# A state-space scan, two expert layers and an attention layer: the causal mask moved to VectorE, the skip term to TensorE, and three moves at the layers' borders

## The chip, the cores and the metric

The kernel runs on one core of a Trainium2 chip. A core has five engines with queues of their own: TensorE (PE in the profile; its weight loads are shown apart as PEld), VectorE (DVE), ScalarE (ACT), GpSimd (POOL) and SyncE (SP), which here only issues transfers. The engines meet at semaphores. Working memory is SBUF, with 128 partitions; the products of TensorE land in PSUM. The metric is the device time of one execution in microseconds (us), the median of several. Less is better.

## The reference, cut to what matters

The input is 4 sequences of 1024 tokens with 128 features. Four layers follow, each added to its input: a state-space layer (Mamba-2 style), a mixture of experts, attention, and the same mixture of experts again. The change touches the first layer and the front of both expert layers.

```python
x = x + mamba(layernorm(x));  x = x + ffn(layernorm(x))
x = x + attention(layernorm(x));  x = x + ffn(layernorm(x))
# mamba
h = h * exp(dt * A) + dt * x[t] * B[t]      # a scan over the tokens, 4 heads of 64, state 128
y = C[t] . h + D * x[t]                     # D is one number a head: the skip term
y = y * silu(z);  y = y * rsqrt(mean(y * y) + eps) * norm_w;  out = y @ W_out.T
# ffn
ys = geglu(x @ Ws1 + bs1) @ Ws2 + bs2       # the shared part, for every token
top2 of x @ Wr + br, w = softmax(top2 / 1.5)   # two weights, their sum is 1
yE = geglu(x @ We1[e] + be1[e]) @ We2[e] + be2[e]
out = ys + sum of w * yE over the two experts
```

## The kernel before

The 4096 tokens are 32 tiles of 128. The scan (`mamba_scan`) works in units of 128 tokens of one sequence, 4 sequences by 8 chunks, 32 units in all. Inside a unit the recurrence is written as products. For each head a 128 by 128 matrix of decays is needed, zero where the source token lies behind the target. The order of work on each engine is written out by hand: `step(unit)` names the stages of one step and how many units ahead or behind each of them is, and a loop runs the steps.

For one unit the stages are these. GpSimd multiplies a triangle of ones with the decay rates (`segments`, L642). TensorE sums them up to exponents in `pD` (`decays`, L367), and adds with a second product (L368, `far` times the identity, in bf16) -1e30 where the source lies behind the target, so that ScalarE's `exp` (L461) gives zero there. TensorE turns the convolved inputs into rows and makes the products of B and C, called G, beside them in `pT` (`front`, L359, L360); ScalarE copies the rows out (L455). VectorE multiplies the decays with G to `M` (`scores`, L548). GpSimd scales the rows of x in three forms at once: by dt, by the weight into the state, and by D (`scaled`, L667). TensorE makes the unit's output `pY` from `M` and from the state, and the state's increment `pS` (`back`, L379, L380, L383). VectorE adds the parts (`from_state` L557, `output` L576) and brings the state `H` forward (`next_state`, L567). GpSimd adds the D part (L651) and gates (L655). TensorE turns the result and projects it (`outputs`, L397, L402); ScalarE copies, squares and sums. Between these stages run the input projection (`in_proj`, L348) and the convolution of a later item: ScalarE's L438 and L440, and three operations of VectorE (L538). Every fourth step ScalarE has four `silu` more (L448), with two loads of function tables.

The expert layer begins with `ffn_route`. In 4 rounds of 8 tiles VectorE adds the residual (L1037 after the scan, L1034 after the attention), takes moments (L1043) and merges them (L103 to L110, L1051, L1053: the last is the `shift`), ScalarE takes the root between (L967) and writes the normalised rows `h` (L976), TensorE turns them (L875), ScalarE copies the turned rows out (`h_copy`, L981), TensorE makes the router's logits (L883), and VectorE adds their bias (`biased_logits`, L1058). Before the change ScalarE copies the turned rows of a round only after the root of the next round. When the logits of the first 24 tiles are there, VectorE chooses the experts (`choose`, from L1074 on), in a long chain that ends with the tables of rows to gather. GpSimd sets up two tables first (L832, L833) and then adds the bias `bs2` of the shared part to the residual rows, 4 tiles at a time, each when its rows are normalised (L837). SyncE stores `h` and then loads the experts' weights; the last load of them is `be2`, copied to all 128 partitions. After the route `ffn_experts` runs 76 tiles of rows through their experts.

The functions are entered one after another, and all engines meet between two of them.

Of the kernel before, what the change touches and what calls it, by code (L numbers as in the profile page):

```python
# [17 lines left out]
P = 128  # L18
# [12 lines left out]
XS_FORMS = 3  # L31
# [83 lines left out]
def mamba_inputs(nc, sh, args):  # L115

    X, hT, zs = sh.X, sh.hT, sh.zs
    with ExitStack() as ctx:
# [25 lines left out]
        z_ready = sem("z_ready")  # L144
# [43 lines left out]
        def _(act):  # L188
# [4 lines left out]
            for n in range(STEPS + 1):  # L193
# [3 lines left out]
                if n >= 1:  # L197
                    for half in range(2):
                        first = (n - 1) * GROUP + half * (GROUP // 2)
                        act.wait_ge(zdt_psum, 2 * n - 1 + half)  # L200
                        nc.scalar.activation(zs[:, first:first + GROUP // 2, :], pZ[half][:, :, 0:D_INNER], ACT.Silu).then_inc(z_ready, 1)
# [30 lines left out]
def mamba_scan(nc, sh, args):  # L232
    X, hT, zs = sh.X, sh.hT, sh.zs
    with ExitStack() as ctx:
# [8 lines left out]
        far = sb("far", [P, P], BF16)  # L243
        M = sb("M", [P, 2, SSM_HEADS, P])
        xf = sb("xf", [P, 2, XS_FORMS, SSM_HEADS, HEADDIM])
        xdt, xw, xD = xf[:, :, 0], xf[:, :, 1], xf[:, :, 2]
# [3 lines left out]
        y3 = sb("y3", [P, 2, SSM_HEADS, HEADDIM])  # L250
# [4 lines left out]
        ssq = sh.ssq  # L255
# [16 lines left out]
        far_ready = sem("far_ready")  # L272
# [18 lines left out]
        y3_ready = sem("y3_ready")  # L291
# [5 lines left out]
        proj_ready = sem("proj_ready")  # L297
        cumulated = [p[:, 0:TILES * SSM_HEADS] for p in pT] + [pD[:, 0, :]]
# [43 lines left out]
        def _(pe):  # L342
# [20 lines left out]
            def decays(unit):  # L363
                q, k = index(unit), unit[1] % 2
                pe.wait_ge(ma_ready, q + 1)
                pe.wait_ge(decay_ready, q)
                nc.tensor.matmul(pD[:], sh.gt[:], ma[:, k, :, :], start=True, stop=False)  # L367
                nc.tensor.matmul(pD[:], sh.ident_bf[:], far[:].unsqueeze(1).broadcast_to([P, SSM_HEADS, P]), start=False,  # L368
                                 stop=True).then_inc(decay_psum, 1)

            def back(unit):
# [8 lines left out]
                nc.tensor.matmul(pY[:, 1, :, :], xs[s][:, 3, b, :], H[:, b, :, :], start=True,  # L380
                                 stop=True).then_inc(y_psum, 1)
# [39 lines left out]
            pe.wait_ge(far_ready, 2)  # L421
# [3 lines left out]
            pe.wait_ge(wn_ready, 2)  # L425
# [4 lines left out]
        def _(act):  # L430
            def pre_copy(item):
# [3 lines left out]
                if odd:  # L435
                    act.wait_ge(hist_clear, 1)
                    nc.scalar.copy(pre[:, m, :, 0:HIST], pX[m % 2][:, :, P - HIST:])
# [79 lines left out]
            act.wait_ge(ssq_ready, CHUNKS)  # L517
# [4 lines left out]
        def _(dve):  # L522
# [19 lines left out]
            def scores(unit):  # L542
                q, k = index(unit), unit[1] % 2
                dve.wait_ge(front_psum, q + 1)
                dve.wait_ge(xB_ready, q + 1)
                dve.wait_ge(decay_ready, q + 1)
# [25 lines left out]
            def output(unit):  # L572
                q, k = index(unit), unit[1] % 2
                dve.wait_ge(y1_ready, q + 1)
                dve.wait_ge(y3_ready, less(q, 1))
# [1784 lines left out]
```

## Time and profile before

| What | us |
|---|---|
| median of 3 runs (1359.11 to 1360.83) | 1360.8 |
| the profiled execution | 1361.48 |
| its span, first to last instruction | 1359.7 |
| scan, from 37.1 to 223.0 in the span | 186 |
| route of the first expert layer, up to the choice, 223.5 to 263.3 | 40 |
| route of the second expert layer, up to the choice, 1046.0 to 1079.3 | 33 |

A row of the timeline has the start in the span, the time that the instructions took from the first start to the last end, the engine, the line of the kernel, the operation and its tiles, and how many instructions are in it (x4). In brackets stands the idle time of the engine just before, and who ended it. Two instructions of one engine overlap a little, so the step from one start to the next is shorter than the duration. A product of float32 data is one instruction in the program and two records in the trace. "Clock" is the clock that TensorE was granted, as a share of full speed.

### The profile page before, as it was taken

What the parts mean: (1) busy time and instruction counts of PE and PEld (TensorE: products, weight loads), DVE (VectorE), ACT (ScalarE), POOL (GpSimd) and SP (SyncE); (2) the same over time, 40 slices, a digit from 0 to 9 for tenths busy, and PEclk for the clock granted to TensorE, in tenths of its full rate; (3) what the DMA queues carried; (4) which work ended last, traced back from release to release, by engine and by line L of the source; (5) the groups of instructions that cost most, each with busy time, mean ns of one, the idle gap of its engine ahead of it and who ended that gap; (6) DMA issues with size and microseconds to landing.
All of it is one profiled execution on the core that took longest, in us unless ns stands there. A gap on an engine that the chain in (4) does not pass through costs nothing. (4 is left out here: it accounts for less than half of the span.)

```text
span 1359.7 us, 34258 instructions
## 1 busy us (share of the span) xinstructions
PE 1132.5 (83%) x9746; PEld 793.5 (58%) x9747; DVE 973.6 (72%) x2254; ACT 856.7 (63%) x2054; POOL 587.5 (43%) x662
## 2 busy tenths in 40 slices
PE   5799994677999994556998998989998687999991
PEld 4367773557999992222333433333334657999991
DVE  4688865685666665759898997979971685666666
ACT  4788883435666663541887887868887534666660
POOL 0277774235777771102222222222222235777771
PEclk9699997588999996665999998989999787999996
DMA  4000000341111113852112111211200351111116
GB/s 118 1 2 0 0 2 16 124 156 36 50 52 50 50 50 116 235 163 62 27 28 51 27 28 37 41 28 29 48 5 2 119 177 32 50 52 50 50 53 193
DMA packets 80997, 81.96 MB, mean 60 GB/s; under 512 B 15890, under 2 KB 65682, under 8 KB 80886
## 3 DMA queue, kind: packets, MB, share of 16 engines
q1 hardware_dynamic: 66422, 56.92, 15.0%
q0 software_dynamic: 10240, 21.52, 5.5%
q10 hardware_dynamic: 4224, 2.10, 0.5%
q8 instruction: 63, 1.03, 0.3%
q14 instruction: 48, 0.39, 0.1%
HBM read 51.20 MB, written 29.23 MB: 59 GB/s over the span
## 5 line engine op out<-in xcount | busy, mean ns | idle before, releaser
L2133 DVE TENSOR_REDUCE ag_cand<-ag_pM 128x8 f32<-128x1024 f32 (+2 forms) x288 | 339.0, 1220 | 33.9 <-PE ag_pM L1952 19.7
L2089 ACT ACTIVATE ag_Pt<-ag_pS 128x512 f32<-128x512 f32 x576 | 309.5, 601 | 83.5 <-PE ag_pS L1978 77.4
L1978 PE MATMUL ag_pS<-a_q,a_k 51*128 51x512 bf16 (+3 forms) x768 | 189.2, 338 | 10.1 <-issue 9.0
L1952 PE MATMUL ag_pM<-a_k,a_q 48*128 48x128 bf16 (+3 forms) x1152 | 174.9, 292 | 16.2 <-DVE ag_cand L2133 10.8
L2018 PE MATMUL ag_pO<-ag_Pt,a_vg 128*32 128x256 f32 (+2 forms) x2304 | 181.0, 397 | 0.4 <-POOL ag_Pt L1907 0.4
L1907 POOL TENSOR_SCALAR_AFFINE_SELECT ag_Pt<-ag_Pt 128x512 f32<-128x512 f32 (+1 forms) x96 | 75.6, 789 | 230.6 <-ACT ag_Pt L2089 229.3
L707 POOL DMA_INDIRECT f_xg<-h_rows,f_source x152 | 147.7, 971 | 62.5 <-issue 44.5
L1978 PEld LDWEIGHTS ag_pS<-a_q,a_k 51*128 51x128 bf16 x768 | 56.7, 95 | 139.1 <-ACT ag_Pt L2089 113.3
L1410 DVE SCALAR_TENSOR_TENSOR f2e_act_r<-f2e_pA,f2e_w,f2e_gl 128x128 f32<-128x128 f32 x228 | 66.0, 345 | 36.4 <-ACT f2e_gl L1364 35.3
L1410 DVE SCALAR_TENSOR_TENSOR f1e_act_r<-f1e_pA,f1e_w,f1e_gl 128x128 f32<-128x128 f32 x228 | 65.9, 345 | 34.4 <-ACT f1e_gl L1364 34.3
L1276 POOL DMA_INDIRECT results<-f2e_yb,f_row x76 | 75.9, 999 | 32.2 <-issue 21.7
L1276 POOL DMA_INDIRECT results<-f1e_yb,f_row x76 | 75.6, 994 | 31.1 <-issue 21.7
L1952 PEld LDWEIGHTS ag_pM<-a_k,a_q 48*128 48x128 bf16 x1152 | 65.4, 98 | 39.6 <-DVE ag_cand L2133 29.5
L2018 PEld LDWEIGHTS ag_pO<-ag_Pt,a_vg 128*32 128x32 f32 x2304 | 48.5, 109 | 66.8 <-issue 42.3
L1325 PE MATMUL f2e_pY<-f_We,f2e_act_r 128*128 x456 | 65.2, 279 | 4.2 <-issue 2.7
L1325 PE MATMUL f1e_pY<-f_We,f1e_act_r 128*128 x456 | 65.2, 279 | 4.1 <-issue 2.1
L1364 ACT ACTIVATE f2e_gl<-f2e_pG,f2e_w 128x128 f32<-128x128 f32 x228 | 66.6, 362 | 1.7 <-PE f2e_pG L1298 1.5
L1364 ACT ACTIVATE f1e_gl<-f1e_pG,f1e_w 128x128 f32<-128x128 f32 x228 | 66.7, 362 | 1.6 <-PE f1e_pG L1298 1.5
L1298 PE MATMUL f2e_pG<-f2e_xT,f2e_w 128*128 128x128 f32 x456 | 64.8, 279 | 0.0
L1298 PE MATMUL f2e_pA<-f2e_xT,f2e_w 128*128 128x128 f32 x456 | 64.3, 278 | 0.0
L1298 PE MATMUL f1e_pG<-f1e_xT,f1e_w 128*128 128x128 f32 x456 | 64.0, 277 | 0.0
L1298 PE MATMUL f1e_pA<-f1e_xT,f1e_w 128*128 128x128 f32 x456 | 64.0, 277 | 0.0
(347 smaller groups left out, 2544.6 us busy)
## 6 DMA issues: line engine op xcount, KB each, us to landing
f_W<-in_We SPq DMA_DIRECT2D x8, 1152.0 KB, 11.1
qk_parts<-a_part SPq DMA_DIRECT2D x16, 384.0 KB, 3.2
a_q<-qk_parts SPq DMA_DIRECT2D x28, 192.0 KB, 3.7
a_k<-qk_parts SPq DMA_DIRECT2D x28, 192.0 KB, 4.6
f_We<-in_We SPq DMA_DIRECT2D x8, 576.0 KB, 12.7
all_big<-results SPq DMA_DIRECT2D x16, 256.0 KB, 3.2
qk_parts<-a_part SPq DMA_DIRECT2D x16, 256.0 KB, 3.5
f2e_back<-results SPq DMA_DIRECT2D x16, 256.0 KB, 5.6
```

Source lines behind the costliest of these rows:

```text
L707: nc.gpsimd.indirect_dma_start(sh.xg[j % UNROLL][:], None, sh.h_dram, bass.IndirectOffsetOnAxis(ap=sh.source[:, j:j + 1], axis=0)).then_in ...
L1276: nc.gpsimd.indirect_dma_start(sh.results, bass.IndirectOffsetOnAxis(ap=sh.row[:, j:j + 1], axis=0), yb[j % 2][:], None).then_inc(y_out[j ...
L1298: t = nc.tensor.matmul(p[:, k, :], w1[u][:, m * P:(m + 1) * P], xT[s][:], start=True, stop=True)
L1325: t = nc.tensor.matmul(pY[:, 0:D], act_r[s][:, k, :], sh.We2[:, ds(e, 1), k, :].rearrange("p a d -> p (a d)"), start=(k == 0), stop=(k == ...
L1364: t = nc.scalar.activation(gl[s][:, k, :], pG[s][:, k, :], ACT.Gelu, bias=w[:, BE1 + k:BE1 + k + 1])
L1410: t = nc.vector.scalar_tensor_tensor(act_r[s][:, k, :], pA[s][:, k, :], w[:, BE1 + KR + k:BE1 + KR + k + 1], gl[s][:, k, :], ALU.add, ALU. ...
L1907: nc.gpsimd.affine_select(diag, diag, pattern, ALU.is_ge, zero, base=0, channel_multiplier=-1).then_inc(masked, 1)
L1952: t = nc.tensor.matmul(pM[p][:, r, at * P:(at + count) * P], q[s][rows, j, qt * P:(qt + 1) * P], k[s][rows, j, first * P:(first + count) * ...
L1978: return nc.tensor.matmul(out[:, at * P:at * P + n], k[s][lanes, j, kt * P:(kt + 1) * P], q[s][lanes, j, tiles.start * P:tiles.stop * P], ...
L2018: t = nc.tensor.matmul(pO[32 * h:32 * h + 32, cols[0] * P:cols[1] * P], vg[s][:, key, h, :], src[:, at * P:at * P + n], start=first, stop= ...
L2089: nc.scalar.activation(Pt[u % UNIT_SLOTS][:, r, :], pS[slot][:], ACT.Exp, scale=SCALE).then_inc(s_taken, 1)
L2133: nc.vector.tensor_reduce(out, src, AX, ALU.max).then_inc(m_taken, 1)
```

## The change

In the scan, the second product of `decays` with `far` goes. VectorE masks G in place in PSUM (`causal`), and then makes `M` from it. A table `skip` holds the identity's columns times D; two products of the convolved x with it open the accumulation of `pY`, so GpSimd's addition of the D part goes and its scaling has two forms in place of three. The root of the mean square (`rms`) is taken at the end of the scan, where it stood at the start of the first route. In the route, ScalarE copies the turned rows of a round right after it has written them. The bias `bs2` is no longer added to the residual rows: as a token's two expert weights sum to 1, GpSimd adds it once to the 12 rows of `be2`, whose load SyncE now issues first.

```diff
 def decays(unit):  # TensorE
-    nc.tensor.matmul(pD[:], sh.gt[:], ma[:, k, :, :], start=True, stop=False)
-    nc.tensor.matmul(pD[:], sh.ident_bf[:], far[:].unsqueeze(1).broadcast_to([P, SSM_HEADS, P]), start=False,
-                     stop=True).then_inc(decay_psum, 1)
+    nc.tensor.matmul(pD[:], sh.gt[:], ma[:, k, :, :], start=True, stop=True).then_inc(decay_psum, 1)
 def back(unit):
+    for m in range(2):
+        nc.tensor.matmul(pY[:, 0, 2 * m:2 * m + 2, :], xs[s][:, m, b, :], skip[:, m, :, :], start=(m == 0), stop=False,
+                         skip_group_check=True)
     for h in range(SSM_HEADS):
-        nc.tensor.matmul(pY[:, 0, h, :], M[:, k, h, :], xdt[:, k, h, :], start=True, stop=True)
+        nc.tensor.matmul(pY[:, 0, h, :], M[:, k, h, :], xdt[:, k, h, :], start=False, stop=False,
+                         skip_group_check=True)
...
+def causal(unit):  # VectorE
+    dve.wait_ge(front_psum, q + 1)
+    dve.wait_ge(xB_ready, q + 1)
+    G = pT[k][:, 3 * P:4 * P]
+    nc.vector.tensor_tensor(G, G, sh.le[:], ALU.mult).then_inc(g_ready, 1)
 def scores(unit):
-    dve.wait_ge(front_psum, q + 1)
-    dve.wait_ge(xB_ready, q + 1)
+    dve.wait_ge(g_ready, q + 1)
...
-nc.vector.tensor_scalar(far[:], sh.gt[:], -FAR, None, ALU.mult).then_inc(far_ready, 1)
-nc.vector.tensor_copy(sh.coef[:, :, 2, :], sh.Dskip[:].unsqueeze(1).broadcast_to(per_head)).then_inc(sp_dve, 1)
+nc.vector.tensor_tensor(skip[:, m, :, :], sh.ident[:].rearrange("p (h e) -> p h e", h=2),
+                        spread(sh.Dskip[:, 2 * m:2 * m + 2], HEADDIM), ALU.mult).then_inc(wn_ready, 1)
...
 def gated(unit):  # GpSimd
-    nc.gpsimd.tensor_tensor(y3[:, k, :, :], y2[:, k, :, :], xD[:, k, :, :], ALU.add).then_inc(y3_ready, 1)
...
 # ffn_route, SyncE
+sp.dma_start(sh.W1[:, :, BE2:], args["be2"].partition_broadcast(P)).then_inc(be2_in, 16)
...
-sp.dma_start(sh.W1[:, :, BE2:], args["be2"].partition_broadcast(P)).then_inc(sh.experts_in, 16)
 # GpSimd
-for n in range(STEPS):
-    pool.wait_ge(h_ready, n * GROUP + GROUP)
-    x = X[:, n * GROUP:(n + 1) * GROUP, :]
-    nc.gpsimd.tensor_tensor(x, x, bs2[:].unsqueeze(1).broadcast_to([P, GROUP, D]), ALU.add).then_inc(biased, 1)
+pool.wait_ge(be2_in, 16)
+be2 = sh.W1[:, :, BE2:]
+nc.gpsimd.tensor_tensor(be2, be2, bs2[:].unsqueeze(1).broadcast_to([P, EXPERTS, D]), ALU.add).then_inc(nos_ready, 1)
 # ScalarE
 for q in range(ROUNDS):
     deviations(q)
-    if q >= 1:
-        both(h_copy, q - 1)
     both(normalised, q)
+    both(h_copy, q)
```

TensorE's queue in the scan, one step of the steady part, before (`m_pT` are the turned rows and G, `m_pX` the input projection, `m_pY` the output, `m_pS` the state's increment, `m_pD` the exponents):

```order
L359 MATMUL m_pT<-all_ident,m_xs 128x128 x3
L360 MATMUL m_pT<-m_xs 128x128
L348 MATMUL m_pX<-m_hT,m_W_inT 128x512
L379 MATMUL m_pY<-m_xf,m_M 128x64 x4
L380 MATMUL m_pY<-m_H,m_xs 128x256
L383 MATMUL m_pS<-m_xf,m_xB 128x256
L367 MATMUL m_pD<-m_ma,all_gt 128x512
L368 MATMUL m_pD<-m_far,all_ident_bf 128x512
```

And the same step now:

```order
L357 MATMUL m_pT<-all_ident,m_xs 128x128 x3
L358 MATMUL m_pT<-m_xs 128x128
L346 MATMUL m_pX<-m_hT,m_W_inT 128x512
L375 MATMUL m_pY<-m_skip,m_xs 128x128 x2
L378 MATMUL m_pY<-m_xf,m_M 128x64 x4
L380 MATMUL m_pY<-m_H,m_xs 128x256
L383 MATMUL m_pS<-m_xf,m_xB 128x256
L365 MATMUL m_pD<-m_ma,all_gt 128x512
```

The bf16 product at the end of the step is gone, and two float32 products stand in front of `m_pY`.

ScalarE's queue at the border between the scan and the first route, and in its first rounds, before (`all_ssq` are the sums of squares, `f_hT` the turned rows, x2 and x8 the two groups of 4 tiles in a round):

```order
L484 COPY all_big<-m_pO 128x128 x2
L234 UNCONDITIONAL_BRANCH
L956 UNCONDITIONAL_BRANCH
L985 ACT_TABLE_LOAD
L985 ACTIVATE f1r_rms<-all_ssq 128x32
L967 ACTIVATE f1r_std<-f1r_var,all_eps 128x8
L976 ACTIVATE f1r_h<-all_X,f1r_shift,f1r_rstd 128x128 x8
L967 ACTIVATE f1r_std<-f1r_var,all_eps 128x8
L981 COPY f_hT<-f1r_pT 128x512 x2
L976 ACTIVATE f1r_h<-all_X,f1r_shift,f1r_rstd 128x128 x8
```

The same place now:

```order
L483 COPY all_big<-m_pO 128x128 x2
L517 ACT_TABLE_LOAD
L517 ACTIVATE all_rms<-all_ssq 128x32
L233 UNCONDITIONAL_BRANCH
L961 UNCONDITIONAL_BRANCH
L972 ACTIVATE f1r_std<-f1r_var,all_eps 128x8
L981 ACTIVATE f1r_h<-all_X,f1r_shift,f1r_rstd 128x128 x8
L986 COPY f_hT<-f1r_pT 128x512 x2
L972 ACTIVATE f1r_std<-f1r_var,all_eps 128x8
L981 ACTIVATE f1r_h<-all_X,f1r_shift,f1r_rstd 128x128 x8
```

The table load and the root moved ahead of the branch that ends the scan, and the two copies of the turned rows moved ahead of the next round's root. In the queue of the second route the copies stand at the same place, with two copies of the attention's rows behind them in its first two rounds.

## Rows read from the trace of the kernel before

**Rows 1.** Busy by stretch: us; PE, PEld, DVE, ACT, POOL (instructions); clock; DMA share, GB/s.

```profile
120.00:135.00 15.00, 15.00 (x86) 11.18 (x85) 12.76 (x33) 12.38 (x31) 13.04 (x15) 1.00 0.00 0
223.50:263.30 39.80, 16.87 (x74) 15.27 (x75) 25.79 (x105) 17.99 (x44) 11.39 (x10) 0.50 0.15 47
```

**Rows 2.** Timeline of TensorE in the scan (columns as told above).

```profile
77.59 0.38 PE L368 MATMUL m_pD<-m_far,all_ident_bf 128*128 128x512 bf16 x1
...
128.09 0.38 PE L368 MATMUL m_pD<-m_far,all_ident_bf 128*128 128x512 bf16 x1
128.31 0.38 PE L397 MATMUL m_pO<-all_ident,m_y 128*128 128x128 f32 x2
128.52 0.61 PE L402 MATMUL m_pO<-m_Wn,m_yT 128*128 128x128 f32 x4
128.97 0.49 PE L359 MATMUL m_pT<-all_ident,m_xs 128*128 128x128 f32 x3
...
133.00 0.38 PE L368 MATMUL m_pD<-m_far,all_ident_bf 128*128 128x512 bf16 x1
...
178.64 0.38 PE L368 MATMUL m_pD<-m_far,all_ident_bf 128*128 128x512 bf16 x1
```

**Rows 3.** Timeline of VectorE: a 128x128 product, and a step of the scan.

```profile
37.12 0.29 DVE L592 TENSOR_TENSOR m_dtx<-m_dtx,m_dt_bias 128x128 f32<-128x128 f32 x1 [7.93 <-PEq L118]
...
132.02 0.42 DVE L557 TENSOR_TENSOR m_y<-m_pY,m_exp_cum 128x256 f32<-128x256 f32 x1 [0.81 <-PE m_pY L380]
```

**Rows 4.** Timeline of the scan: where ScalarE or GpSimd is late.

```profile
117.13 0.69 DVE L548 TENSOR_TENSOR m_M<-m_decay,m_pT 128x512 f32<-128x512 f32 x1 [1.24 <-ACT m_decay L461]
...
214.13 1.08 PE L379 MATMUL m_pY<-m_xf,m_M 128*128 128x64 f32 x8 [0.82 <-POOL m_xf L667]
```

**Rows 5.** Timeline at the border between the scan and the first route.

```profile
222.71 0.27 ACT L484 COPY all_big<-m_pO 128x128 f32<-128x128 f32 x1 [0.86 <-PE m_pO L402]
223.48 1.28 ACT L985 ACT_TABLE_LOAD   x1 [0.51 <-PEq L234]
...
223.85 1.89 POOL L833 COPY f1r_place_nos<-all_place_no_bf 128x2048 bf16<-128x2048 bf16 x1
...
225.43 1.24 DVE L1037 SCALAR_TENSOR_TENSOR all_X<-all_big,f1r_rms,all_X 128x128 f32<-128x128 f32 x4
```

**Rows 6.** Timeline of the first route.

```profile
230.97 0.17 DVE L1053 SCALAR_TENSOR_TENSOR f1r_shift<-f1r_mean,f1r_rstd 128x8 f32<-128x8 f32 x1
...
231.17 3.19 ACT L976 ACTIVATE f1r_h<-all_X,f1r_shift,f1r_rstd 128x128 f32<-128x128 f32 x8 [0.47 <-DVE f1r_shift L1053]
...
232.87 1.12 PE L875 MATMUL f1r_pT<-all_ident,f1r_h 128*128 128x128 f32 x4 [10.20 <-ACT f1r_h L976]
...
233.01 3.11 DVE L1037 SCALAR_TENSOR_TENSOR all_X<-all_big,f1r_rms,all_X 128x128 f32<-128x128 f32 x4
...
234.44 1.26 POOL L837 TENSOR_TENSOR all_X<-all_X,all_bs 128x512 f32<-128x512 f32 x1 [0.28 <-ACT f1r_h L976]
...
238.73 3.59 PE L883 MATMUL f1r_pY<-all_Wr,f_hT 128*128 128x12 f32 x16 [3.20 <-ACT f_hT L981]
...
240.65 0.21 DVE L1058 TENSOR_TENSOR f1r_L<-f1r_pY,all_br 128x48 f32<-128x48 f32 x1 [2.01 <-PE f1r_pY L883]
...
263.30 0.45 DVE L1074 TENSOR_REDUCE f1r_top<-f1r_L 128x24 f32<-128x288 f32 x1
```

**Rows 7.** Timeline of the second route, VectorE around the start of the choice.

```profile
1076.83 0.17 DVE L1053 SCALAR_TENSOR_TENSOR f2r_shift<-f2r_mean,f2r_rstd 128x8 f32<-128x8 f32 x1
...
1079.32 0.45 DVE L1074 TENSOR_REDUCE f2r_top<-f2r_L 128x24 f32<-128x288 f32 x1
...
1080.75 1.51 DVE L1076 TENSOR_TENSOR f2r_T<-f2r_T,all_rev 128x288 f32<-128x288 f32 x1
```

**Rows 8.** Transfers of the first route: issue, KB, us to landing.

```profile
h_rows<-f1r_h SPq DMA_DIRECT2D x8, 256.0 KB, 2.3
```

**Rows 9.** Busy by stretch, as Rows 1, while the last weights arrive.

```profile
285.00:286.00 1.00, 0.00 (x0) 0.00 (x0) 1.00 (x1) 0.00 (x0) 0.00 (x0) 1.00 1.19 284
```

More of the change, by code:

```diff
@@ L30 @@
 HIST = TAPS - 1
-XS_FORMS = 3
+XS_FORMS = 2
 class Shared:
@@ L200, in _ @@
                         act.wait_ge(zdt_psum, 2 * n - 1 + half)
-                        nc.scalar.activation(zs[:, first:first + GROUP // 2, :], pZ[half][:, :, 0:D_INNER], ACT.Silu).then_inc(z_ready, 1)
+                        nc.scalar.activation(zs[:, first:first + GROUP // 2, :], pZ[half][:, :, 0:D_INNER], ACT.Silu)
                         nc.scalar.copy(dtx[:, first:first + GROUP // 2, :],
@@ L242, in mamba_scan @@
         xB = sb("xB", [P, NB, D_INNER + D_STATE])
-        far = sb("far", [P, P], BF16)
         M = sb("M", [P, 2, SSM_HEADS, P])
         xf = sb("xf", [P, 2, XS_FORMS, SSM_HEADS, HEADDIM])
-        xdt, xw, xD = xf[:, :, 0], xf[:, :, 1], xf[:, :, 2]
+        xdt, xw = xf[:, :, 0], xf[:, :, 1]
+        skip = sb("skip", [P, 2, 2, HEADDIM])
         H = sb("H", [P, NB, SSM_HEADS, HEADDIM])
@@ L424, in _ @@
             front((0, 0, 0))
[L425 removed]
+            pe.wait_ge(wn_ready, 4)
             steps(pe, step)
@@ L540, in tap @@
                 return stage
-            def scores(unit):
+            def causal(unit):
                 q, k = index(unit), unit[1] % 2
@@ L545, in scores @@
                 dve.wait_ge(xB_ready, q + 1)
+                G = pT[k][:, 3 * P:4 * P]
+                nc.vector.tensor_tensor(G, G, sh.le[:], ALU.mult).then_inc(g_ready, 1)
+            def scores(unit):
+                q, k = index(unit), unit[1] % 2
+                dve.wait_ge(g_ready, q + 1)
                 dve.wait_ge(decay_ready, q + 1)
@@ L574, in output @@
                 dve.wait_ge(y1_ready, q + 1)
-                dve.wait_ge(y3_ready, less(q, 1))
+                dve.wait_ge(y4_ready, less(q, 1))
                 nc.vector.tensor_tensor(y2[:, k, :, :], y1[:, k, :, :], pY[:, 0, :, :], ALU.add).then_inc(y2_ready, 1)
@@ L579, in step @@
                 item = ITEMS_AHEAD - 1
-                for stage, d in ((tap(1), item), (scores, 0), (tap(2), item), (from_state, -BACK), (tap(3), item),
+                for stage, d in ((tap(1), item), (causal, 0), (scores, 0), (tap(2), item), (from_state, -BACK), (tap(3), item),
                                  (output, -BACK), (next_state, -BACK)):
@@ L632, in _ @@
             steps(dve, step)
+            dve.wait_ge(ssq_ready, CHUNKS)
+            nc.vector.tensor_scalar(ssq[:], ssq[:], 1.0 / D_INNER, EPS, ALU.mult, ALU.add).then_inc(rms_step, 1)
+            dve.wait_ge(rms_step, 2)
+            nc.vector.reciprocal(rms[:], rms[:]).then_inc(rms_step, 1)
+            dve.wait_ge(rms_step, 3)
         @block.gpsimd
@@ L665, in scaled @@
                 pool.wait_ge(state_psum, less(q, 1))
-                pool.wait_ge(y3_ready, less(q, 1))
                 nc.gpsimd.tensor_tensor(xf[:, k, :, :, :], x, spread(form.rearrange("p a f h -> p (a f) h"), HEADDIM),
@@ L981, in h_copy @@
                 nc.scalar.copy(hT[:, n * GROUP * P:(n + 1) * GROUP * P], pT[n % 2][:]).then_inc(hT_ready, 1)
-            if not AFTER_ATTENTION:
-                act.wait_ge(rms_done, 1)
-                nc.scalar.activation(rms[:], sh.ssq[:].rearrange("p b c -> p (b c)"), ACT.Sqrt).then_inc(rms_done, 1)
             if AFTER_ATTENTION:
@@ L990, in _ @@
                 deviations(q)
-                if q >= 1:
-                    both(h_copy, q - 1)
                 both(normalised, q)
+                both(h_copy, q)
                 if AFTER_ATTENTION and q + 2 < ROUNDS:
                     both(comb_copy, q + 2)
-            both(h_copy, ROUNDS - 1)
             def gelu(n):
@@ L1059, in biased_logits @@
                                         br[:].unsqueeze(1).broadcast_to([P, GROUP, EXPERTS]), ALU.add).then_inc(logits_ready, 1)
-            if not AFTER_ATTENTION:
-                nc.vector.tensor_scalar(sh.ssq[:], sh.ssq[:], 1.0 / D_INNER, EPS, ALU.mult, ALU.add).then_inc(rms_done, 1)
-                dve.wait_ge(rms_done, 2)
-                nc.vector.reciprocal(rms[:], rms[:]).then_inc(rms_done, 1)
-                dve.wait_ge(rms_done, 3)
             def choose(first, last):
```

41 lines of the change are left out of this document (18 added, 23 removed).

## The prediction

> **What bounds the kernel now.** I read the table of busy time by stretch first, for who is full where, then the timeline of the engine that is, then the others' timelines for waits that end at it. In the steady scan TensorE runs without a gap (15.00 us of 15.00 us) at clock 1.00, while VectorE works 12.76 us, ScalarE 12.38 us and GpSimd 13.04 us [rows 1]. The reader is to see how evenly the records follow each other: a step from one `far` product to the next is 133.00 − 128.09 = 4.91 us [rows 2]. From 77.59 to 178.64 us there are 20 steps, 101.05 us [rows 2]; 20 × 4.91 = 98.2, so 2.85 us are stalls of TensorE behind late inputs.
>
> In the first route the picture turns: every engine idles most of the time, TensorE is at clock 0.50, and VectorE is the busiest with 25.79 us of 39.80 [rows 1]. VectorE's timeline shows the chain: it waits 2.01 us for the logits (`f1r_pY`) before it goes to the next round; these wait for the copy of the turned rows, which ScalarE makes only behind the next round's root (TensorE waits 3.20 us for `f_hT`) [rows 6]. Three such rounds stand between the first `shift` and the choice.
>
> **The scan, part by part.** *TensorE.* The `far` product takes 128.31 − 128.09 = 0.22 us of issue and goes. The two `skip` products are four records of 128x128 in float32; four such records (L402) hold the engine 128.97 − 128.52 = 0.45 us [rows 2]. Net +0.23, so a step is 5.14 us where TensorE alone sets it, and 20 of them need 102.8 us against 101.05. I let the 2.85 us of stalls vanish, because they come from ScalarE and GpSimd being late by some tenths of a microsecond a step, and each of these now has 0.23 us more: **+1.75**. For the 12 units outside, where TensorE is not full, 12 × 0.23 = 2.8 is the full price; GpSimd's late `m_xf`, 0.82 us [rows 4], goes with its lighter load, and I take about as much again for the other waits there: **+1**. Together **+2.7**. Below, all of the outer 12 are hidden and their waits are gained, −1; above, every unit pays and no stall goes, 32 × 0.23 = +7.4.
>
> *GpSimd* loses one of its three scaled forms and the D addition. It is not the bound, so I count nothing except through the stalls above.
>
> *VectorE* gets the mask, 128x128 with one operand in PSUM. No row shows it. A 128x128 product in SBUF takes 0.29 us, one from PSUM with twice the columns 0.42 [rows 3], with four times 0.69 [rows 4]. I take 0.3, near the row with its own columns. The step holds VectorE for 4.91 − 0.81 = 4.10 us, since it waits 0.81 in it [rows 3]; with the mask 4.4, below TensorE's 5.14. So the cost lies beside TensorE, and would decide only above 5.14 − 4.10 = 1.04 us. In the chain decays, `M`, `pY` it stands ahead of the decays' arrival: VectorE waits up to 1.24 us for `m_decay` [rows 4], and G is ready with the turned rows.
>
> *End of the scan.* The last copy ends at 222.98, the table load begins at 223.48 behind the meeting of the engines, and the first residual starts at 225.43, 1.95 us later [rows 5]. The load and the root now stand before the meeting, which still takes its 0.5: 222.98 + 1.95 + 0.5 = 225.43. Order alone changed, **0**. What it moves is GpSimd: its 1.89 us copy of `place_nos` ran while VectorE waited [rows 5], and now begins beside the first residuals.
>
> **The first route.** Count from the first residual, T0 = 225.43. Before, the choice starts at 263.30, 37.9 later [rows 5, 6].
>
> *Locks.* Two additions of `bs2`, 1.26 us each, lie beside the four residuals at 233.01, and these take 3.11 us where the same four take 1.24 undisturbed [rows 5, 6]: 1.87 lost of 2.52, 74%. VectorE's operation with two SBUF inputs stands still for most of a GpSimd operation that reads SBUF. The additions go (they are spread over the rounds), and two other things come early. `place_nos`: 0.74 × 1.89 = 1.4. The new addition to `be2`, 1536 columns, is three times the 512 of 1.26 us, 3.8 us or a little less: 3.6. It waits for `be2`, 768 KB; at 284 GB/s [rows 9] that is 2.7 us, and a transfer of 256 KB took 2.3 us to land [rows 8], of which 0.9 is bytes, so 1.4 fixed. The load lands about 4 us after the route's start, in the middle of the first residuals, and the lock is 0.74 × 3.6 = 2.7. Sum 4.1; bounds 0 (both fall beside one-input operations) and 5.5 (all of both).
>
> The Trainium skill (SBUF — State Buffer, Who interferes with whom) says that a VectorE instruction with two SBUF inputs contends with a GpSimd instruction that reads SBUF, and that the loser stands still for the whole instruction; it speaks against joining eight short additions into a long one on VectorE's path. The trace has 74%, not all [rows 5, 6]. By the rule whole, the locks are 1.4 longer here and 0.9 in the second route, and the sum would come to 1357, inside the forecast's own range below.
>
> *Rounds.* From T0 to the first `shift` is 5.7 us [rows 5, 6], so now 9.8. From a `shift` to its logits: 3.2 for the rows of `h`, 1.1 for the turning of the last four tiles, 3.6 for 16 records of logits at half clock [rows 6], about 0.5 for copy and starts: 8.4. VectorE's own round without locks is 5.7, so the second `shift` is done (15.5) before the first logits (18.2): it still waits, but 2.7 us instead of a copy behind a root behind a locked round. The third `shift` is at 18.2 + 5.7 = 23.9, its logits 8.0 later (the first group's bias is added meanwhile), the choice at 32.3: 5.6 earlier than 37.9: **−5.6**. Bounds: −4.2 with locks over the whole of both operations, −9.7 without locks; TensorE at full clock would give 1.8 more for the last logits.
>
> **The second route.** The last `shift` ends at 1077.00, the choice starts at 1079.32 [rows 7]; these 2.3 us were the wait for two logits. They come earlier now; 0.4 for the two additions of bias stays: −1.9. The product at 1080.75 takes 1.51 us, where a pass over the same 288 columns takes 0.45 [rows 7]; I put the excess on the last addition of `bs2`, which goes: −1.06. In the first three rounds the freed waits for logits stand against the lock by `be2` (2.7; `place_nos` ends before the first residual, as that waits for TensorE) and ScalarE's new order, in which copies come ahead of roots; I take these as equal. **−3.0**; bounds 0 and −5.7.
>
> **Sum.** Profiled execution 1361.48 + 2.7 − 5.6 − 3.0 = 1355.6. Its median over three runs was 0.68 lower, so 1354.9: **1355**. The rest (logit adds, experts, attention) keeps its work; the gathers start with the choice and shift with it.
>
> **Rivals.**
>
> *The locks do not bite.* `be2` lands, or `place_nos` runs, beside moments and small operations with one input in SBUF. For it: VectorE's round is half such operations. Against it: residuals locked 1.87 of 2.52 [rows 6]. Then the first route gains 9.7 and the second 5.7: 1361.48 + 2.7 − 15.4 − 0.68 = **1348**.
>
> *The scan pays in full.* TensorE's waits follow the `silu` burst and stay as long as they are. For it: TensorE is full [rows 1]. Against it: ScalarE gets 0.23 a step more. Price 7.4 in place of 2.7: **1359.7**.
>
> *VectorE becomes the scan's bound: slower.* The mask reads and writes PSUM in place and the `scores` behind it must see its result; if operation and wait hold the engine over 1.04 us, VectorE's step passes 5.14. At 1.5 us it is 5.6, and 28 steps (the 32 without the ends) × 0.46 = 13 instead of 2.7: **1365**. Against it: 256 columns from PSUM in 0.42 [rows 3].
>
> *The early copy buys nothing.* The logits at half clock remain what VectorE waits for, and the round is as long as before; −2 and −1 remain: 1361.48 + 2.7 − 3 − 0.68 = **1360.5**. For it: clock 0.50 in all of the route [rows 1].
>
> **How the numbers follow.** Forecast 0.50 (its own range 1351 to 1358), no locks 0.22, scan in full 0.14, VectorE's bound 0.07, no gain from the copy 0.07. The range leaves out the mask's rival, and a tail below 1347 and between the others: 1347 to 1361. A difference under 0.2%, 2.7 us, is about what a measurement of this kernel cannot tell from no change. Faster (under 1358.1): 0.22 and most of 0.50, plus a little of the full scan, 0.74. Same: the rest of the forecast, most of the full scan and of the copy, 0.17. Slower (over 1363.5): the mask, and a little of unknown, 0.09.
>
> **What would show it.** In the scan: TensorE without gaps and a step of 5.14 us; 5.4 or more with gaps ahead of `pY` would mean the mask. VectorE's mask at 0.3 us and still a wait ahead of `from_state`. In the first route: the addition to `be2` beside residuals that take 3 us and more in place of 1.24, the first `shift` 9.8 us after the first residual, two later ones 8 and 6 apart, the choice at 32. If the first `shift` is at 6 to 7, the locks were overrated; if the choice is at 36, the copies were not what was waited for. In the second: the choice within half a microsecond of the last `shift`. A longer gather or expert stage behind an unchanged amount of work would make the prediction wrong in a place that it does not look at.

## The result, and the profile after

The changed kernel takes 1349.14 us (median of 5 runs, 1348.38 to 1353.45), the kernel before 1360.17 us beside it: a ratio of 0.9926, 95% interval 0.9910 to 0.9943. The forecast was 1355, its range 1347 to 1361. The time lies inside that range, 6 us below the forecast, but below the 1351 to 1358 that the prediction gave the forecast itself, and next to the 1348 of one of its rivals. The profiled execution took 1350.63 us with a span of 1348.9 us, 10.8 less than the 1359.7 us before. Read from the timelines, stage by stage:

| Stage (us, profiled execution) | before | after | difference | forecast |
|---|---|---|---|---|
| start to the first residual | 225.43 | 228.29 | +2.86 | +2.7 |
| first route, to the choice | 37.87 | 30.64 | −7.23 | −5.6 |
| choice, to the first slot numbers | 17.72 | 17.91 | +0.19 | 0 |
| experts, to the first residual of attention | 238.81 | 238.77 | −0.04 | 0 |
| attention's first stage, to the first score product | 90.24 | 87.58 | −2.66 | 0 |
| rest of attention | 438.42 | 438.68 | +0.26 | 0 |
| second route, to the choice | 30.83 | 27.40 | −3.43 | −1.9 |
| choice, to the first slot numbers | 19.85 | 19.65 | −0.20 | −1.1 |
| rest | 260.53 | 259.98 | −0.55 | 0 |

The table of busy time by stretch, for the steady scan and the first route [rows 1]:

```profile
120.00:135.00 15.00, 15.00 (x92) 11.68 (x91) 13.56 (x36) 12.05 (x31) 8.73 (x11) 1.00 0.00 0
228.30:259.00 30.70, 16.46 (x74) 15.25 (x75) 24.70 (x103) 15.90 (x40) 5.50 (x3) 0.50 0.26 78
```

TensorE is full as before, GpSimd fell from 13.04 to 8.73 us, and VectorE rose from 12.76 to 13.56 us. The route has the same half clock. TensorE's timeline over one step of the scan, the counterpart of [rows 2] (L375 are the two skip products):

```profile
129.29 0.38 PE L397 MATMUL m_pO<-all_ident,m_y 128*128 128x128 f32 x2
...
131.37 0.61 PE L375 MATMUL m_pY<-m_skip,m_xs 128*128 128x128 f32 x4
131.81 1.00 PE L378 MATMUL m_pY<-m_xf,m_M 128*128 128x64 f32 x8
...
134.43 0.38 PE L397 MATMUL m_pO<-all_ident,m_y 128*128 128x128 f32 x2
```

The step is 134.43 − 129.29 = 5.14 us, and the skip products hold the engine 131.81 − 131.37 = 0.44. VectorE's mask in the same kernel, and its wait ahead of the output [rows 3]:

```profile
131.06 0.29 DVE L547 TENSOR_TENSOR m_pT<-m_pT,all_le 128x128 f32<-128x128 f32 x1
...
133.45 0.42 DVE L563 TENSOR_TENSOR m_y<-m_pY,m_exp_cum 128x256 f32<-128x256 f32 x1 [0.71 <-PE m_pY L380]
```

The mask takes 0.29 us in PSUM and VectorE still waits 0.71 us for TensorE. The timeline of the first route, VectorE and GpSimd [rows 5, 6] (L838 is the copy of `place_nos`, L841 the addition to `be2`):

```profile
228.29 2.77 DVE L1036 SCALAR_TENSOR_TENSOR all_X<-all_big,all_rms,all_X 128x128 f32<-128x128 f32 x4 [0.55 <-PEq L233]
228.62 2.03 POOL L838 COPY f1r_place_nos<-all_place_no_bf 128x2048 bf16<-128x2048 bf16 x1
233.00 3.15 POOL L841 TENSOR_TENSOR f_W<-f_W,all_bs 128x1536 f32<-128x1536 f32 x1 [2.35 <-DMA f_W<-in_be]
233.94 2.24 DVE L103 TENSOR_TENSOR f1r_mean<-f1r_stats 128x8 f32<-128x8 f32 x1
...
237.43 0.17 DVE L1052 SCALAR_TENSOR_TENSOR f1r_shift<-f1r_mean,f1r_rstd 128x8 f32<-128x8 f32 x1
...
245.24 0.21 DVE L1057 TENSOR_TENSOR f1r_L<-f1r_pY,all_br 128x48 f32<-128x48 f32 x1 [1.50 <-PE f1r_pY L888]
...
250.81 0.17 DVE L1052 SCALAR_TENSOR_TENSOR f1r_shift<-f1r_mean,f1r_rstd 128x8 f32<-128x8 f32 x1
...
258.68 0.21 DVE L1057 TENSOR_TENSOR f1r_L<-f1r_pY,all_br 128x48 f32<-128x48 f32 x1 [1.50 <-PE f1r_pY L888]
258.93 0.45 DVE L1068 TENSOR_REDUCE f1r_top<-f1r_L 128x24 f32<-128x288 f32 x1
```

Both locks are there (a lock is the time that a VectorE operation stands still beside one of GpSimd). Four residuals take 2.77 us in place of 1.24 [rows 5]. A merge operation of 8 columns, otherwise 0.17 us, takes 2.24: it starts 0.94 us after the addition to `be2` and ends at 236.18, with that addition (233.00 + 3.15 = 236.15). The second route, VectorE and GpSimd [rows 7]:

```profile
1043.84 3.19 POOL L841 TENSOR_TENSOR f_W<-f_W,all_bs 128x1536 f32<-128x1536 f32 x1 [2.25 <-DMA f_W<-in_be]
1044.99 2.06 DVE L103 TENSOR_TENSOR f2r_mean<-f2r_stats 128x8 f32<-128x8 f32 x1
...
1068.73 0.17 DVE L1052 SCALAR_TENSOR_TENSOR f2r_shift<-f2r_mean,f2r_rstd 128x8 f32<-128x8 f32 x1
...
1069.27 0.45 DVE L1068 TENSOR_REDUCE f2r_top<-f2r_L 128x24 f32<-128x288 f32 x1
...
1070.25 0.46 DVE L1070 TENSOR_TENSOR f2r_T<-f2r_T,all_rev 128x288 f32<-128x288 f32 x1
...
1076.61 0.21 DVE L1057 TENSOR_TENSOR f2r_L<-f2r_pY,all_br 128x48 f32<-128x48 f32 x1 [1.36 <-PE f2r_pY L888]
```

The choice now starts 0.37 us after the last `shift` in place of 2.32. The product that took 1.51 us beside an addition of `bs2` takes 0.46. A new wait stands behind it: 1.36 us for the logits of the last tiles.

One stage became shorter that the change does not touch. TensorE's timeline in attention's first stage, the turning of the rows, before:

```profile
547.41 1.12 PE L1695 MATMUL aq_pT<-all_ident,aq_h 128*128 128x128 f32 x4 [3.53 <-ACT aq_h L1676]
557.91 1.12 PE L1695 MATMUL aq_pT<-all_ident,aq_h 128*128 128x128 f32 x4 [3.60 <-ACT aq_h L1676]
```

and after:

```profile
542.87 0.76 PE L1688 MATMUL aq_pT<-all_ident,aq_h 128*128 128x128 f32 x4 [3.25 <-ACT aq_h L1669]
553.01 0.66 PE L1688 MATMUL aq_pT<-all_ident,aq_h 128*128 128x128 f32 x4 [3.14 <-ACT aq_h L1669]
```

A step was 557.91 − 547.41 = 10.50 us and is 10.14. The same four products take 1.12 us where the clock granted is half, 0.66 where it is full. In both kernels the clock changes between 0.50 and 1.00 (1.2 and 2.4 GHz) inside each step; what differs is whether the full part reaches the turning. Before, it is at 1.00 from about 554 to 557 us and at 0.50 again when the turning starts at 557.91; after, it is at 1.00 from about 550.4 us on and still there at 553.01.

### The profile page after: what moved, and what is told of

Same layout as the page of the kernel before. It is cut to its first block and busy times, and to the rows that moved or that the text cites. A ratio compares the mean times of both kernels' runs of the same rounds, so it can differ in the third digit from the quotient of the medians.

```text
span 1348.9 us, 34403 instructions
## 1 busy us (share of the span) xinstructions
PE 1136.9 (84%) x9842; PEld 806.0 (60%) x9843; DVE 984.0 (73%) x2286; ACT 857.8 (64%) x2054; POOL 537.9 (40%) x616
## 5 line engine op out<-in xcount | busy, mean ns | idle before, releaser
L653 POOL TENSOR_TENSOR m_ma<-all_le,m_a 128x512 f32<-128x512 f32 x32 | 33.2, 1038 | 92.6 <-DVE m_a L623 46.4
```

## The experiments

My theory after the result had three parts. The scan costs what TensorE is given more to do. In the routes the early copy pays, and the bias move nearly cancels itself, since it takes away short locks and adds long ones. The rest, attention's first stage above all, is the granted clock and not the change. The rivals: the bias move is a good part of the gain, the scan gives something through the freed GpSimd, and the clock is a bystander. The first group undoes the change into its parts; each edit is put into the kernel before. The edits are shown shortened.

### The scan's two edits alone: scan_only

```diff
+ causal(unit)                              # VectorE
+ two skip products open pY                 # TensorE
- far product, D form and D addition
```

> The kernel before with the two edits of the scan alone (mask by VectorE, D x by TensorE). My theory: TensorE sets the scan's step, 5.14 us as in the changed kernel, and the first residual of the route starts 2.9 us later than before (228.3 in place of 225.4 us); the route up to the choice keeps its 37.9 us. About 1363 us, slower by 0.2%. Rival: part of the gain of the change comes from the scan (GpSimd is freed of two operations and VectorE of their locks): then no slower than 1360. A third theory concerns the attention layer, whose first stage took 2.4 us less in the changed kernel with the same work: if that comes from where TensorE's clock rises and falls relative to the stage, it may appear here too, or not, as the start is moved by 2.9 us.

Measured: 1364.02 us against 1359.46, ratio 1.0034 (1.0023 to 1.0044), so slower by 0.3%, as the theory has it. From the 6th to the 25th exponent product (19 steps) TensorE takes 97.65 us, in the changed kernel 97.65, before 95.81. The first residual came at 226.77, less late than I wrote, because this execution had reached the 6th product at 80.22 us and the one before at 81.90; 1.31 of these 1.68 us lie ahead of the scan's first instruction (35.81 and 37.12), where the edit changes nothing. Counted from there, the first residual is 2.65 us later than before. The profiled execution has 3.3 us more in the rest of attention and 2.1 more in the experts, which the edit does not touch, so not all of the 4.6 us between the medians can be put on the scan. Attention's first stage took 87.93 us here: the low value appears with no edit in the routes.

### The mask alone: mask_only

```diff
- nc.tensor.matmul(pD[:], sh.ident_bf[:], far..., start=False, stop=True)
+ nc.vector.tensor_tensor(G, G, sh.le[:], ALU.mult)
  # D x stays with GpSimd
```

> The kernel before with the mask by VectorE alone; D x stays with GpSimd. My theory (TensorE sets the step of the steady scan): the 0.22 us of the far product go from each step, 4.69 us in place of 4.91, with stalls of at most what there are now, so the scan up to the first residual is 4 to 5 us shorter than before, and the whole 1354 to 1356 us. Rival: as the step shrinks GpSimd (4.3 us of work a step) and ScalarE's silu burst become what TensorE waits for, and the step stays at 4.85 to 4.95: 1359 to 1360.

Measured: 1356.82 us against 1359.78, ratio 0.9977 (0.9963 to 0.9991). This lies between the theory (1354 to 1356) and its rival (1359 to 1360). The 19 steps take 93.23 us, 4.91 a step on average, which is the rival's number. TensorE's timeline shows how that comes about:

```profile
81.75 0.38 PE L394 MATMUL m_pO<-all_ident,m_y 128*128 128x128 f32 x2
...
86.44 0.38 PE L394 MATMUL m_pO<-all_ident,m_y 128*128 128x128 f32 x2
...
95.51 1.10 PE L366 MATMUL m_pD<-m_ma,all_gt 128*128 128x512 f32 x2 [0.17 <-ACT m_decay L457]
```

and ScalarE's:

```profile
93.47 1.28 ACT L457 ACT_TABLE_LOAD   x1
94.77 0.60 ACT L457 ACTIVATE m_decay<-m_pD 128x512 f32<-128x512 f32 x1
```

Between the first two rows lies a step without a gap, 4.69 us. Once in four steps ScalarE loads a table for `exp` behind its burst of `silu`, `m_decay` comes late, and TensorE waits for it (the third row). 93.23 − 19 × 4.69 = 4.1 us of stalls, where the kernel before has 95.81 − 19 × 4.91 = 2.5 and the changed one 97.65 − 19 × 5.14 = 0. That these stalls are all ScalarE's is not shown: of TensorE's waits from 70 to 180 us the trace puts 1.4 us on `m_decay` and 0.8 on others, and leaves the rest without a name. Both theories had a half: TensorE's step shrinks by 0.22, and a part is given back in stalls, some of them behind ScalarE. So the mask gains 2.6 us in these steps and the skip products cost 4.4.

### The early copy alone: copy_only

```diff
-                if q >= 1:
-                    both(h_copy, q - 1)
                 both(normalised, q)
+                both(h_copy, q)
```

> The kernel before with the early copy of the turned rows alone. My theory: the order of the copies is what pays in the routes, and the additions of bs2 stay as locks on residuals: first route, from the first residual to the choice, about 30 us in place of 37.9 (first shift 5.7, second 13.3, third about 21.5, choice 8.4 later); second route 2 to 3 us shorter up to the choice, 1.5 of lock inside the choice stays. About 1350 us. Rival: the bias move gives half of the route's gain (7.2 us in the changed kernel), so the copy alone gives 3 to 4 us there: about 1355.

Measured: 1345.42 us against 1359.46, ratio 0.9905 (0.9885 to 0.9924). One of the five edits alone is faster than all of them together. The first route is 28.67 us, the second 24.22. Its timeline at the first choice, VectorE and GpSimd (L837 adds `bs2`):

```profile
223.38 1.24 DVE L1035 SCALAR_TENSOR_TENSOR all_X<-all_big,f1r_rms,all_X 128x128 f32<-128x128 f32 x4
...
252.05 0.45 DVE L1072 TENSOR_REDUCE f1r_top<-f1r_L 128x24 f32<-128x288 f32 x1
...
253.36 1.27 POOL L837 TENSOR_TENSOR all_X<-all_X,all_bs 128x512 f32<-128x512 f32 x1 [4.70 <-ACT f1r_h L976]
254.00 0.94 DVE L1076 TENSOR_TENSOR f1r_hot<-all_rev,f1r_pick 128x288 f32<-128x288 f32 x1
254.98 1.51 DVE L1078 SCALAR_TENSOR_TENSOR f1r_T<-f1r_hot,f1r_L 128x288 f32<-128x288 f32 x1
```

The choice comes 28.67 us after the first residual, and now the last two additions of `bs2` lie beside the choice itself: 0.94 and 1.51 us for products that take 0.46 alone. That is 1.5 us of the 9.2 given back. The rival of a shared gain is out. The second route gained 6.6 us, where I had written 2 to 3; how much of that is the order of the copies and how much the clock, this run does not part (mask_locks, below).

### The bias move alone: bias_only

```diff
+            sp.dma_start(be2...)                # SyncE, now its first load
-            for n in range(STEPS): ... nc.gpsimd.tensor_tensor(x, x, bs2...)
+            pool.wait_ge(be2_in, 16)
+            nc.gpsimd.tensor_tensor(be2, be2, bs2..., ALU.add)
```

> The kernel before with the bias put into be2 alone, copies late as before. My theory: the new locks at the start of the route (1.5 us by place_nos stay hidden here as the residuals start late; about 2 us by the addition to be2) cancel what the eight additions cost (1.9 + 0.8 + 0.8 us in the first route, 1.0 + 1.5 in the second); first route 36 to 38 us in place of 37.9, the whole 1358 to 1360. Rival: the eight additions were a third of the route's idle time, and the whole comes to 1355 or less.

Measured: 1358.64 us against 1359.46, ratio 0.9995 (0.9978 to 1.0012): no difference, as expected. The first route is 36.96 us. Its timeline, GpSimd's addition and VectorE:

```profile
229.27 3.16 POOL L836 TENSOR_TENSOR f_W<-f_W,all_bs 128x1536 f32<-128x1536 f32 x1 [3.71 <-DMA f_W<-in_be]
229.39 3.08 DVE L103 TENSOR_TENSOR f1r_mean<-f1r_stats 128x8 f32<-128x8 f32 x1
...
241.40 0.21 DVE L1058 TENSOR_TENSOR f1r_L<-f1r_pY,all_br 128x48 f32<-128x48 f32 x1 [2.01 <-PE f1r_pY L883]
```

The merge operation meets the long addition near its start and stands still for nearly all of it, 3.08 us in place of 0.17, and the wait for the logits is 2.01 us as before [rows 6].

### The locks moved: locks_moved

```diff
+            pool.wait_ge(rstd_done, 4)          # behind the second shift
             nc.gpsimd.tensor_copy(place_nos...)
             pool.wait_ge(be2_in, 16)
+            pool.wait_ge(route, ROUTE_DIFF)     # behind the difference of the gates
             nc.gpsimd.tensor_tensor(be2, be2, bs2...)
```

This is put into the changed kernel.

> The changed kernel with GpSimd's two large operations moved to places where VectorE waits: the copy of place_nos behind the second shift, where VectorE waits for logits, the addition to be2 behind the difference of the gates, where VectorE waits 3.7 us for the gelu. My theory (a VectorE operation with two SBUF inputs stands still beside a GpSimd operation that reads SBUF): the first residuals take 1.24 us again in place of 2.77 and the first merge operation 0.17 in place of 2.24, so the first route is 3.6 us shorter; in the second, 1.9 off the first merge operation, of which some is lost again to waits for TensorE. 1344 to 1346 us in place of 1349. Rival: the rounds are held by the logits at half clock, and the choice comes as late as before: 1348 to 1349.

Measured: 1342.81 us, ratio 0.9886 (0.9868 to 0.9904) to the kernel before, some 6 us under the changed kernel. The timeline of its first route, VectorE and GpSimd:

```profile
228.27 1.14 DVE L1038 SCALAR_TENSOR_TENSOR all_X<-all_big,all_rms,all_X 128x128 f32<-128x128 f32 x4 [0.55 <-PEq L233]
232.30 0.17 DVE L103 TENSOR_TENSOR f1r_mean<-f1r_stats 128x8 f32<-128x8 f32 x1
239.59 1.89 POOL L839 COPY f1r_place_nos<-all_place_no_bf 128x2048 bf16<-128x2048 bf16 x1 [10.94 <-DVE f1r_shift L1054]
...
255.20 0.45 DVE L1070 TENSOR_REDUCE f1r_top<-f1r_L 128x24 f32<-128x288 f32 x1
...
265.03 3.17 POOL L843 TENSOR_TENSOR f_W<-f_W,all_bs 128x1536 f32<-128x1536 f32 x1 [23.55 <-DVE all_gate L1111]
268.60 0.75 DVE L1102 SCALAR_TENSOR_TENSOR f1r_act_s<-f1r_pH,all_bs,f1r_gl 128x512 f32<-128x512 f32 x1 [3.72 <-ACT f1r_gl L1003]
```

The residuals are back at 1.14 us and the merge operation at 0.17; the addition now lies in VectorE's wait for the `gelu` (3.72 us ahead of 268.60). The route is 255.20 − 228.27 = 26.93 us, 3.7 less than in the changed kernel, as expected. The second route is 23.96 us, 3.4 less, where its lock was worth 1.9. The next run shows that a difference of this size there need not come from the lock.

### The best of both: mask_locks

```diff
 # locks_moved, but D x on GpSimd as before the change
-    nc.tensor.matmul(pY..., skip[:, m, :, :], ...)
+    nc.gpsimd.tensor_tensor(y3, y2, xD, ALU.add)
```

> The changed kernel with GpSimd's two large operations where VectorE waits, as in locks_moved, and D x back on GpSimd in the scan (three scaled forms, the addition), so the mask on VectorE is the scan's only edit. Against locks_moved (1342.8) it differs in the two skip products alone. My theory: they cost TensorE 0.45 us a step, 20 steps and part of the others, so 7 to 9 us less: 1334 to 1336. Rival: GpSimd is loaded again and its late rows stall TensorE, half of it comes back: 1338 to 1340.

Measured: 1337.87 us, ratio 0.9845 (0.9818 to 0.9871), 4.9 under locks_moved: between the two numbers, and by the number the rival's. But its mechanism is not what brings the number. The first residual starts here:

```profile
219.12 1.14 DVE L1041 SCALAR_TENSOR_TENSOR all_X<-all_big,all_rms,all_X 128x128 f32<-128x128 f32 x4 [0.55 <-PEq L234]
```

That is 9.15 us earlier than in locks_moved (228.27), of which 1.12 lie ahead of the scan: the scan gives the 7 to 9 us that I wrote. The 19 steps take 93.22 us as in mask_only, so the same stalls are here, and TensorE's waits for GpSimd do not show among them. What is missing in the total is lost behind the scan: 3.8 us in the second route and 2.8 in attention's first stage (90.52 us against 87.72), which have the same instructions in both. Its first route is 26.93 us, equal to that of locks_moved. Its second route has the same instructions as there and takes 27.75 us in place of 23.96. The stretch from 10 to 20 us after the first residual, busy time and clock, in locks_moved:

```profile
1047.91:1057.91 10.00, 9.73 (x70) 9.33 (x70) 6.15 (x27) 7.89 (x21) 1.89 (x1) 0.83 0.17 54
```

and in mask_locks:

```profile
1041.23:1051.23 10.00, 9.76 (x53) 9.52 (x53) 4.56 (x20) 5.79 (x15) 1.89 (x1) 0.61 0.17 54
```

The mean clock granted is 0.83 in the one and 0.61 in the other, with nearly the same busy time of TensorE; in 10 us it gets 70 records done or 53.

### TensorE kept busy: warm, best16, best22

```diff
+            for _ in range(8 if q else 30):     # first route, ahead of the turning
+                nc.tensor.matmul(pH[3]..., sh.ident_bf[:], sh.ident_bf[:]..., start=True, stop=True)
...
+                warm(1 - s, 10)                 # attention, behind each step; 16, 22
...
+            warm(0, 28)                         # ahead of its first step
```

The added products stand in locks_moved (warm) and in mask_locks (best16, best22).

> locks_moved with products on TensorE whose results nobody reads: 30 ahead of the first turning in the first route and 8 ahead of each later one, 28 ahead of the first step of attention's first stage and 10 behind each of its steps. They stand where TensorE waits. My theory: the granted clock, 0.50 in the first route and about 0.65 in attention's first stage, is what stretches the turning, the logits and the projections on the chain, and where this clock rises and falls relative to the stage's steps is what made the 2.4 us that the changed kernel gained there with the same work. With TensorE kept busy the clock is 1.00 in both: the route is 1.5 to 2 us shorter than 26.9, the stage 10 to 16 us shorter than 87.7, the whole 1325 to 1332. Rival: the stage is bound by VectorE and ScalarE, the clock is a bystander: within 2 us of 1342.8, or longer, if the added products get in the way.

Measured: 1336.93 us, ratio 0.9832 (0.9812 to 0.9851). This misses the 1325 to 1332 that I wrote. The first route is 24.50 us in place of 26.93, a little more than expected: the 16 records of logits take 1.9 us in place of 3.4. Attention's first stage is 86.34 us, far less of a gain than I wrote. Its timeline of TensorE (L1694 turns, L1699 projects):

```profile
516.05 0.60 PE L1694 MATMUL aq_pT<-all_ident,aq_h 128*128 128x128 f32 x4
517.32 1.98 PE L1699 MATMUL aq_pQ<-aq_hTs,all_Wqk 128*128 128x512 f32 x4 [0.67 <-ACT aq_hTs L1680]
...
524.25 0.63 PE L1694 MATMUL aq_pT<-all_ident,aq_h 128*128 128x128 f32 x4 [1.89 <-ACT aq_h L1675]
525.55 3.56 PE L1699 MATMUL aq_pQ<-aq_hTs,all_Wqk 128*128 128x512 f32 x4 [0.68 <-ACT aq_hTs L1680]
...
534.06 0.66 PE L1694 MATMUL aq_pT<-all_ident,aq_h 128*128 128x128 f32 x4 [1.90 <-ACT aq_h L1675]
```

The first step has its projections at full clock and takes 8.20 us; the second has them at half clock and takes 9.81. Hence the two other counts.

> mask_locks with the unread products of warm, 16 instead of 10 behind each step of attention's first stage. In warm the stage's first step ran at clock 1.00 and took 8.2 us, the later ones at 0.83 took 9.9, with the projections at half clock in them. My theory: what decides a step is the clock that its projections get; with 16 products the clock stays at 1.00 in more of them, steps of about 8.2 us, the stage 75 to 78 us in place of 90.5; the first route 24.5 in place of 26.9; the whole 1320 to 1326 us. Rival: the projections fall to half clock again whatever stands between the steps, the stage stays at 86 and the whole at 1330 to 1333.

> As best16 with 22 products behind each step. My theory: at 0.22 us each these are 4.9 us, and at clock 1.00 a step leaves about 4 us beside its own work, so some stand ahead of the next turning, which is late by up to 1 us a step, unless 16 leave the clock low: if best16 keeps the clock at 1.00, this one is 3 to 8 us slower than it; if not, it is faster than it by up to 10 us. Rival: no difference, as the stage is held by VectorE and ScalarE.

Measured: best16 1329.17 us, ratio 0.9770 (0.9754 to 0.9786); best22 1330.44 us, 0.9788 (0.9764 to 0.9812). TensorE in best16:

```profile
508.93 0.60 PE L1697 MATMUL aq_pT<-all_ident,aq_h 128*128 128x128 f32 x4
510.21 1.98 PE L1702 MATMUL aq_pQ<-aq_hTs,all_Wqk 128*128 128x512 f32 x4 [0.68 <-ACT aq_hTs L1683]
...
517.13 0.63 PE L1697 MATMUL aq_pT<-all_ident,aq_h 128*128 128x128 f32 x4 [0.60 <-ACT aq_h L1678]
518.43 1.98 PE L1702 MATMUL aq_pQ<-aq_hTs,all_Wqk 128*128 128x512 f32 x4 [0.68 <-ACT aq_hTs L1683]
...
533.67 0.66 PE L1697 MATMUL aq_pT<-all_ident,aq_h 128*128 128x128 f32 x4 [0.56 <-ACT aq_h L1678]
```

and VectorE in the fifth step:

```profile
548.94 1.14 DVE L1454 SCALAR_TENSOR_TENSOR all_X<-all_big,all_gate,all_X 128x128 f32 x4 [6.08 <-DMA all_big<-results]
```

The first three steps take 8.2 to 8.3 us with their projections at 1.98, so the clock is what made them 10. I had expected all eight so. In the fifth VectorE waits 6.08 us for rows of `results` that a transfer brings back, the projections behind that wait are at half clock again (3.78 us), and the stage is 83.01 us where I had written 75 to 78: the transfers are the next thing that it waits for. The whole misses my 1320 to 1326.

best22 misses too. I had expected it 3 to 8 us slower if the clock stays up in best16; by the medians it is 1.3 slower, and the single times overlap (1328.07 to 1330.20 and 1329.34 to 1334.88). Its first four steps are 8.7 to 8.8 us, as each turning starts right behind the added products, and its stage is 84.33. Two other stages differ with the same instructions: the first route is 26.42 us against 24.85 in best16, with one group of logits at 3.42 us again, and the second 23.95 against 27.62. So the added products do not hold the clock up in every execution. best16 has the lowest median that I measured, 20 us under the changed kernel; best22 is not told apart from it.

## Why the forecast came out as it did

**The scan** was sized right, by its sum. The step is 5.14 us, the skip products 0.44 against the 0.45 taken, the mask 0.29 against 0.3, VectorE waits on. The stalls vanished, as assumed: 97.65 us is 19 × 5.14. The sum of +2.7 measured +2.86. What I did not see is what each of its two edits does to the stalls. By their issue alone they are worth 19 × 0.22 = −4.2 and 19 × 0.44 = +8.4 us in the 19 steps; measured they are −2.6 and +4.4, as the stalls grow where the step shrinks (from 2.5 to 4.1) and go where it grows.

**The first route** went by the steps forecast, most of them a little shorter. To the end of the first `shift` 9.31 us (forecast 9.8), on to the second group's logits 7.64 (8.4), on to the third `shift` 5.74 (5.7), to its last logits 7.70 (8.0), the choice 0.25 later (0.4). Two terms were mis-sized. The locks took 1.53 + 2.07 = 3.6 us and not 4.1, and the second one not where I put it: `be2` landed 4.7 us after its issue, behind the residuals of the first round, and met a merge operation. (The 1.24 us that I took as undisturbed ran beside the end of `place_nos`; locks_moved has 1.14, and so 1.63 + 2.07 = 3.7, which is what moving the locks gave.) And I had made the way from a `shift` to its logits 0.8 too long. Of this 0.2 are the 16 records of logits, 3.43 us in place of 3.6; that the rest is the first group's copy, which can run beside the turning of the second, is argued and not shown.

**The lock's rule.** I had made 74% of a GpSimd operation from four residuals that lay beside two additions and ran partly between them. The rows show that a merge operation of 8 columns, with two SBUF inputs, that starts beside the long addition ends with it (236.18 and 236.15 us; 3.08 of 3.16 us in bias_only). A longer one ends a little later: the product of 288 columns at 254.00 in copy_only ends 0.31 us after the addition beside it. What such a meeting costs is about the rest of GpSimd's operation at that moment, and the one-input operations ahead of it are the rebate: the moments, which also ran beside the addition, took their usual 0.87 us for four. The Trainium skill (SBUF — State Buffer, Who interferes with whom) says that a VectorE instruction with two SBUF inputs contends with a GpSimd instruction that reads SBUF, and calls the shared pair of ports an exclusive lock; the rows just given agree with a lock that is held to the end, and not with a share of 74%.

**The second route** missed in two terms that nearly offset each other. The gain inside the choice was real (1.51 to 0.46 us, and 0.91 to 0.46 in the product ahead of it), but I did not ask what is late next: the last tiles' logits, 1.36 us, so the choice gained 0.20 and not 1.06. The three rounds that I had put at zero gained 1.5 us. Here only the sum was near, −3.6 against −3.0, and that was luck in part: this stage moves by as much with no edit in it. In mask_only, whose routes are those of the kernel before, the same two stretches took 32.60 and 17.14 us in place of 30.83 and 19.85, and locks_moved and mask_locks differ by 3.8 us.

**Attention's first stage**, −2.66 us, has no place in the prediction. Executions of the stage with the same instructions took 87.6 to 87.9 us (after, scan_only, locks_moved) or 89.7 to 90.5 (before, mask_only, copy_only, bias_only, mask_locks), and warm and best16 show that the clock given to its products sets the step. So the stage's instructions are the same and the clock is what differs. The three short executions are those of the kernels with the skip products in the scan, and the five long ones those without; each is one profiled execution, and no run shows how the one would lead to the other. Why the clock fell one way in one kernel and the other way in another stays open. Without these 2.66 us the measured time would be near 1352, inside the forecast's own range; that the total lies nearer to a rival is owed to them and to the terms of the routes above.

**The rivals.** The measured time lies next to the 1348 of the rival without locks, but that nearness is chance and the rival is out: the locks bit in both routes, 3.6 and 1.9 us, and moving them gave 3.7 us in the first. The scan paid no full price; VectorE did not become its bound; the early copy did not buy nothing, it bought 14 us alone.

**What the change is worth in parts.** By the medians of each against the kernel before: scan edits +4.6, early copy −14.0, bias move −0.8; together −10.3, against −11.0 for the whole, which has the moved root besides (no run tests that alone). These numbers hold what the clock does in stages that an edit does not touch: the scan edits are 2.65 us in the scan itself, and the copy is 9.2 us in the first route, where the clock is 0.50 throughout. The early copy carries the change, the bias move gives nothing where it stands, and the skip products take back more than the mask gains. No run has the early copy and the mask without the bias move.

## What to carry to other kernels

A copy that frees the next consumer belongs directly behind its producer: in this kernel ScalarE's order alone gave more than the whole change. An operation of GpSimd that reads SBUF is best tied to a semaphore that VectorE raises just ahead of a long wait, since the two-input operations of VectorE that met one here stood still to its end. Work moved onto the engine that is full costs its issue time less the stalls that it fills (here 4.4 us of 19 × 0.44 = 8.4), so move it to one that waits, and then look for the burst that sets the pace next.

## What had not been expected of the hardware

With the granted clock of TensorE, executions of the same instructions differ by 3 to 4 us in one stage: 23.96 and 27.75 us in the second route (clock 0.83 and 0.61 in the stretch shown), 87.7 and 90.5 in attention's first stage. Products whose results nobody reads, put into the waits, brought 16 records of logits from 3.4 to 1.9 us and four of the projections from 3.78 to 1.98, and the kernel from 1337.87 to 1329.17 us. They did so in most groups and not in all: with 10 of them behind each step projections ran at half clock again, 3.56 us, and with 16 or 22 some still did.
